# Two attention layers in split fp32: first group of each layer by plain products, and another PSUM bank for the lone product A12

## The edit

Group 0 of each layer is made by four plain blocks of products (A11, A12, A21, A22 against x blocks, 512 columns wide, both k halves summed in PSUM), which need four splits of weights for each block column instead of seven. The four summed weight blocks are split later; for the second layer all the weight splits and loads are spread over other slots, and two of its four weight pairs are loaded in another order and a second time. The bias product is made by VectorE and one matmul with ones. The projection's weights are split in two halves, the first layer's in slot 0. The lone product A12 goes into the upper half of `att` bank 0, whose lower half holds a part of the scores; it went into `acc` bank 3, which the projection uses. The order within a round is changed as well.

```diff
-        chain_bank, diff_bank, side_bank = acc[:, 0, 0:HALF], acc[:, 1, 0:HALF], acc[:, 3, 0:HALF]
+        chain_bank, diff_bank, side_bank = acc[:, 0, 0:HALF], acc[:, 1, 0:HALF], att[:, 0, HALF:2 * HALF]
...
                 elif e == A12:
-                    if r >= 1:
-
-                        pe.wait_ge(side_done, r)
-                    if r >= PAIRS + 2:
-
-                        pe.wait_ge(residual_done, r - PAIRS - 1)
+
+                    pe.wait_ge(masked_done, r - PAIRS + 1)
                     bank = side_bank
...
+            def plain_product(r, kh, m):
+
+                group, j = r // PAIRS, r % PAIRS
+                e = ((A11, A12), (A21, A22))[m][kh]
+
+                pe.wait_ge(w_lo_done, w_count(group // STAGES, j, e))
...
+                tokens = slice(B11, B12 + 1, B12 - B11) if kh == 0 else slice(B21, B22 + 1, B22 - B21)
+                for kk in range(2):
+                    for i, (w, xs) in enumerate(((wqk_hi, x_hi), (wqk_hi, x_lo), (wqk_lo, x_hi))):
+                        last = nc.tensor.matmul(plain_banks(r)[m], w[:, PLACE.get(e, e), kk, P * j:P * (j + 1)],
+                                                xs[:, tokens, kk, :], start=(kh == 0 and kk == 0 and i == 0),
+                                                stop=(kh == 1 and kk == 1 and i == 2), skip_group_check=True)
...
# attend
+                if pair + 1 + PAIRS < ALL_PAIRS:
+                    pe.wait_ge(side_done, chained(pair + 2 + PAIRS))
# project
-                pe.wait_ge(side_done, min(pair + 6, ALL_PAIRS))
...
# PE, slot(k, p)
+                elif plain(k + 1):
+                    plain_product(r, 0, 0)
+                    plain_product(r, 0, 1)
+                    transpose_probs(pair - 1, k)
...
                 elif within:
-                    for e in (A11, A12, S2, S3):
+                    for e in (A11, S3, A12, S2):
                         product(r, e)
...
# DVE, before the first slot
-            for e in (T1, T2, T3, T4):
-                sum_first_x(e)
-            split_pair(0, 0, PLAIN)
-            for e in (T2, T3, T1, T4):
-                split_first_x(e)
...
+            for j in range(BLK):
+                split_pair(0, j, PLAIN)
+            transpose_x(1, range(KT))
+            for e in (T1, T2, T3, T4):
+                sum_x(e)
...
# second layer's weights, by (stage, slot)
-EARLY = {(STAGES - 1, 0): ((3, PLAIN),)}
-LATE = {(STAGES - 2, 0): ((0, PLAIN),), (STAGES - 2, 1): ((0, SUMMED), (1, PLAIN)),
-        (STAGES - 2, 2): ((1, SUMMED), (2, PLAIN)), (STAGES - 1, 0): ((2, SUMMED), (3, SUMMED))}
+LATE_V = {(STAGES - 1, 0): (0, 1)}
+LATE = {(STAGES - 2, 2): ((0, PLAIN),), (STAGES - 2, 3): ((1, PLAIN),), (STAGES - 1, 1): ((2, PLAIN), (3, PLAIN)),
+        (STAGES - 1, 2): ((0, SUMMED),), (STAGES - 1, 3): ((1, SUMMED), (2, SUMMED)), (STAGES, 2): ((3, SUMMED),)}
...
# SP: the two pairs of second-layer weights, before the first slot and now in stage 1
-            sp.wait_ge(pw_lo_done, 1)
-            sp.wait_ge(bias_mixed, 2)
-            for j in range(2):
-                load_pair(j)
...
+                    if (k, p) == (1, 0):
+
+                        sp.wait_ge(pw_lo_done, 2)
+                        sp.wait_ge(bias_mixed, 2)
+                        for j in range(2):
+                            load_pair(j)
```

More of the change, by code:

```diff
@@ L62 @@
[L62 to L73, removed]
+LAYER_ROUNDS = BLK * STAGES
@@ new lines, in plain, with x_order, x_count @@
+def plain(group):
+    return group % STAGES == 0
+def x_order(group):
+    if group == 0:
+        return B11, B12, B21, B22
+    if plain(group):
+        return B11, B21, B22, B12
+    if plain(group - 1):
+        return T2, T3, T1, T4, B11, B21, B22, B12
+    return B11, B21, T2, T3, T1, B22, T4, B12
+X_COUNT = {}
+for _group in range(2 * STAGES):
+    for _e in x_order(_group):
+        X_COUNT[_group, _e] = len(X_COUNT) + 1
+def x_count(group, e=None):
+    return X_COUNT[group, x_order(group)[-1] if e is None else e]
@@ new lines, in w_count, with plain_rounds, chained, summed_groups @@
+def w_count(layer, j, e):
+    summed = e in SUMMED
+    return 2 * BLK * BLK * layer + BLK * BLK * summed + BLK * j + (SUMMED if summed else PLAIN).index(e) + 1
+def plain_rounds(r):
+    return min(r, BLK) + min(max(r - LAYER_ROUNDS, 0), BLK)
+def chained(r):
+    return r - plain_rounds(r)
+def summed_groups(group):
+    return group - (group > 0) - (group > STAGES)
+LATE_V = {(STAGES - 1, 0): (0, 1)}
+LATE = {(STAGES - 2, 2): ((0, PLAIN),), (STAGES - 2, 3): ((1, PLAIN),), (STAGES - 1, 1): ((2, PLAIN), (3, PLAIN)),
+        (STAGES - 1, 2): ((0, SUMMED),), (STAGES - 1, 3): ((1, SUMMED), (2, SUMMED)), (STAGES, 2): ((3, SUMMED),)}
@@ L161, in build @@
         v_raw_loaded = [sem(f"v_raw_loaded{half}") for half in range(2)]
-        proj_raw_loaded = sem("proj_raw_loaded")
+        proj_raw_loaded = [sem(f"proj_raw_loaded{half}") for half in range(2)]
         mixed_raw_loaded = sem("mixed_raw_loaded")
@@ L269, in weight_source, with pair_raw_count, plain_banks @@
                 return w_sum[:, j % 2]
-            return raw_block(layer, j, *{A11: (0, 0), A12: (0, 1), A22: (1, 1), S2: (0, 0), S3: (1, 0), S4: (0, 1)}[e])
+            return raw_block(layer, j, *{A11: (0, 0), A12: (0, 1), A21: (1, 0), A22: (1, 1),
+                                         S2: (0, 0), S3: (1, 0), S4: (0, 1)}[e])
+        def pair_raw_count(j, blocks):
+            return 128 * (j // 2 + 1 + (2 if blocks is SUMMED else 0))
+        def plain_banks(r):
+            first = 2 * (r % 2) if r < BLK else 0
+            return acc[:, first, :], acc[:, first + 1, :]
         def x_source(e):
@@ L372, in stage @@
                 for p in range(PAIRS):
-                    if k == STAGES - 2 and p >= 2:
-                        sp.wait_ge(w_lo_done, SPLIT_COUNT[1, p - 2, S4])
-                        load_pair(p)
+                    if (k, p) == (1, 0):
[3 more added lines that the diff above has]
+                            load_pair(j)
+                    if (k, p) == (STAGES - 2, 3):
+                        sp.wait_ge(w_lo_done, w_count(1, 0, A22))
+                        load_second_v(0)
+                    if (k, p) == (STAGES - 1, 0):
+                        sp.wait_ge(w_lo_done, w_count(1, 1, A22))
+                        load_second_v(1)
                     if (k, p) == (STAGES - 1, 1):
-                        sp.wait_ge(w_lo_done, len(SPLIT_COUNT))
-                        for half in range(2):
-                            load_second_v(half)
+                        for j in (2, 3):
+                            sp.wait_ge(vw_lo_done, j + 1)
+                            load_pair(j)
                     if (k, p) == (STAGES - 1, 2):
-                        sp.wait_ge(vw_lo_done, 4)
-                        sp.dma_start(w_raw[:], proj_rows(1)).then_inc(proj_raw_loaded, 16)
+                        for j in (0, 1):
+                            sp.wait_ge(w_lo_done, w_count(1, j + 2, A22))
+                            load_pair(j)
+                    if (k, p) == (STAGES - 1, 3):
+                        sp.wait_ge(w_lo_done, w_count(1, 0, S4))
+                        load_pair(2)
+                    if (k, p) == (STAGES, 0):
+                        for half, j in ((1, 1), (0, 2)):
+                            sp.wait_ge(w_lo_done, w_count(1, j, S4))
+                            load_proj(1, half)
+                    if (k, p) == (STAGES, 2):
+                        sp.wait_ge(pw_lo_done, 4)
+                        load_pair(3)
                     if p == 0 and k < LAST - 1:
@@ L390, in stage @@
                                 sp.wait_ge(stored[b], 16 * (k - STAGES + 3))
-                        sp.wait_ge(x_lo_done, x_count(k + 1, T4))
+                        if plain(k + 1):
+                            sp.wait_ge(xT_ready, KT * (k + 2))
+                        else:
+                            sp.wait_ge(x_lo_done, x_count(k + 1, T4))
                         load_x_in(int(k + 2 >= STAGES), n + 2 * PAIRS)
@@ L421, in product @@
                 group, j = r // PAIRS, r % PAIRS
[L422 to L425 removed]
+                s = chained(r)
+                if plain(group - 1):
+                    pe.wait_ge(w_lo_done, w_count(group // STAGES, j, e))
                 if j == 0:
@@ L460, in product @@
                 last.then_inc({A12: side_ready, S3: diff_ready, A22: diff_ready}.get(e, chain_ready), 1)
+            def plain_product(r, kh, m):
+                group, j = r // PAIRS, r % PAIRS
+                e = ((A11, A12), (A21, A22))[m][kh]
+                pe.wait_ge(w_lo_done, w_count(group // STAGES, j, e))
+                if j == 0:
+                    for block_of_x in ((B11, B12), (B21, B22))[kh]:
+                        pe.wait_ge(x_lo_done, x_count(group, block_of_x))
+                if kh == 0 and m == 0:
+                    if group and j == 0:
+                        pe.wait_ge(chain_saved, 4 * chained(r))
```

(188 more changed lines are left out.)

251 lines of the change are left out of this document (123 added, 128 removed).

## The computation

```python
qkv = x @ Wqkv + bqkv                      # 16 heads of 32
scores = einsum('bhnd,bhmd->bhnm', q, k) / sqrt(32)
scores = where(adj + eye > 0, scores, finfo.min)
y = einsum('bhnm,bhmd->bhnd', softmax(scores), v)
x = layernorm(x + y @ Wproj + bproj)
```

## Baseline

| | before |
|---|---|
| median of three runs | 1830.59 us (1827.86 to 1833.53) |
| the profiled execution | 1832.19 us, span 1830.2 us |
| PE busy | 1769.6 us (97%) |
| DVE busy | 1484.3 us (81%) |
| ACT busy | 921.1 us (50%) |
| POOL busy | 849.7 us (46%) |
| chain that ended last: products of q and k (L457), 5376 matmuls of 256 columns | 36% of the span |
| chain that ended last: values (L479), 1488 matmuls of 512 columns | 20% of the span |
| chain that ended last: all of PE | 91% of the span |

### Its profile

How to read it: one execution, slowest core, us unless ns; L and a number is a source line. 1 busy time by engine, 2 the same in 40 slices (tenths; PEclk the granted TensorE clock), 3 DMA queues, 4 the chain that set the end, 5 groups by cost and what they waited for, 6 DMA issues and landing times.

```text
span 1830.2 us, 59063 instructions
## 1 busy us (share of the span) xinstructions
PE 1769.6 (97%) x25872; PEld 1539.8 (84%) x25872; DVE 1484.3 (81%) x2005; ACT 921.1 (50%) x1727; POOL 849.7 (46%) x799
## 2 busy tenths in 40 slices
PE   5899999999999999999899999999999999999996
PEld 4688888888888888888778888888888888888885
DVE  6588887888878888878978888888878888888887
ACT  5455454555545555545545555554555554445532
POOL 3455344555344455435633545543545553445511
PEclk9999999999999999999999999999999999999999
DMA  7321222221222221123312222212222212222111
GB/s 151 93 54 37 65 70 61 65 65 37 64 66 60 70 61 49 53 65 71 87 60 65 59 71 59 59 43 65 65 66 59 66 37 65 65 65 60 43 47 42
DMA packets 115279, 114.47 MB, mean 63 GB/s; under 512 B 7760, under 2 KB 79440, under 8 KB 115024
## 3 DMA queue, kind: packets, MB, share of 16 engines
q1 hardware_dynamic: 114384, 109.65, 23.9%
q10 hardware_dynamic: 640, 1.05, 0.3%
HBM read 77.12 MB, written 33.55 MB: 60 GB/s over the span
## 4 chain that ended last, share of the span: by engine, by line
PE 91%; DVE 4%; ACT 2%; issue 1%; DMA 1%; SPq 1%; POOL 0%; POOLq 0%; DVEq 0%; ACTq 0%
PE acc L457 36%; PE acc L479 20%; PE acc L559 19%; PE att L521 6%; PE att L508 5%; PE att L538 5%; DVE wqk_lo L877 1%; DMA x_in<-in_x 1%; DVE probs L913 0%; DVE x_res L947 0%; SPq L325 0%; DVE x_lo L870 0%; ACT x_hi L699 0%; DVE stats L950 0%; ACT probsT L734 0%
## 5 line engine op out<-in xcount | busy, mean ns | idle before, releaser
L457 PE MATMUL acc<-x_hi,wqk_hi 128*128 128x256 f32 x1792 | 542.9, 303 | 21.6 <-DVE wqk_lo L877 7.9
L457 PE MATMUL acc<-x_lo,wqk_hi 128*128 128x256 f32 x1792 | 509.3, 284 | 0.0
L457 PE MATMUL acc<-x_hi,wqk_lo 128*128 128x256 f32 x1792 | 505.6, 282 | 0.9 <-issue 0.9
L1088 POOL TENSOR_TENSOR var_eps<-mean_var,epsilon 128x1 f32<-128x1 f32 x128 | 24.5, 192 | 917.6 <-DVE mean_var L953 917.6
L715 ACT ACTIVATE partial<-acc,bias_qkv 128x256 f32<-128x256 f32 x384 | 181.4, 472 | 526.7 <-PE acc L457 525.7
L457 PEld LDWEIGHTS acc<-x_hi,wqk_hi 128*128 128x128 f32 x1792 | 340.8, 190 | 54.4 <-issue 13.8
L457 PEld LDWEIGHTS acc<-x_lo,wqk_hi 128*128 128x128 f32 x1792 | 340.8, 190 | 10.3
L457 PEld LDWEIGHTS acc<-x_hi,wqk_lo 128*128 128x128 f32 x1792 | 341.5, 191 | 0.0
L947 DVE TENSOR_TENSOR x_res<-acc,x_res 128x512 f32<-128x512 f32 x128 | 88.4, 691 | 191.3 <-PE acc L559 190.7
L729 ACT ACTIVATE v_rows<-acc 64x256 f32<-64x256 f32 x496 | 187.3, 378 | 104.8 <-PE acc L479 100.5
L921 DVE TENSOR_TENSOR probs<-probs,row_max 128x1024 f32<-128x1024 f32 x128 | 212.6, 1661 | 4.4
(11 more groups left out here) (92 smaller groups left out, 3143.4 us busy)
## 6 DMA issues: line engine op xcount, KB each, us to landing
x_res<-in_x SPq DMA_DIRECT2D x64, 256.0 KB, 2.8
hidden<-x_res SPq DMA_DIRECT2D x64, 256.0 KB, 2.2
x_in<-hidden SPq DMA_DIRECT2D x64, 256.0 KB, 5.1
x_res<-hidden SPq DMA_DIRECT2D x64, 256.0 KB, 2.7
out<-x_res SPq DMA_DIRECT2D x64, 256.0 KB, 2.3
x_in<-in_x SPq DMA_DIRECT2D x60, 256.0 KB, 5.0
w_raw<-in_L_gnn_Wqkv SPq DMA_DIRECT2D x16, 128.0 KB, 5.9
w_raw<-in_L_gnn_Wproj SPq DMA_DIRECT2D x2, 1024.0 KB, 5.5
```

What stands on the lines that cost most here:

```text
L457: last = nc.tensor.matmul(bank, w[:, e, kk, P * j:P * (j + 1)], xs[:, e, kk, :], start=(e in (A11, A12, S3) and kk == 0 and i == 0), stop= ...
```

## Timing with the edit

Change in run time: +4.7%.

| | before | changed |
|---|---|---|
| median | 1829.94 us (4 runs, 1827.86 to 1833.53) | 1915.67 us (4 runs, 1913.86 to 1918.03) |
| ratio | | 1.047 (95% interval 1.0454 to 1.0485) |
| the profiled execution: span | 1830.2 us | 1912.2 us |
| PE busy | 1769.6 us (97%) | 1786.9 us (93%) |
| DVE busy | 1484.3 us (81%) | 1502.2 us (79%) |

The kernel is 86 us slower. Part 4 of the page of the changed kernel, the chain that ended last: VectorE's mask (L1063), residual (L1097) and statistics (L1100, L1103) are in it now.

A forecast was written before the change was run, and what follows sets the result against it. The prediction took TensorE, 97% busy, to bound every slot. Its terms for wait, head and turn summed as 1830.6 + 84 - 9 - 5 = about 1900 us, range 1872 to 1917.

The forecast's parts named there:

- The wait: TensorE's A12, third product, stands still for VectorE's mask: about 0.7 us in about 120 seven-product slots, +84 us.
- The gap cannot be worked off: VectorE's residual itself waits for the projection, so TensorE's gap before A12 repeats in each slot.
- The head: Start of the kernel: group 0 needs fewer splits and no sums before its products, so pair 2 starts 9 us earlier.
- The turn between the layers: Spread splits remove most of some 13 us of TensorE waits; crowded GpSimd and plain rounds cost; net about -5 us.
- The price of the four plain rounds: 24 wide matmuls at 0.246 us against 42 at 0.123 cost up to 0.7 us in each plain round.
- "Nothing comes back" from elsewhere: The waits dropped from A12 and the projection cost nothing before, so dropping them gains nothing.
- The way to the other side: Mask in time or gap hidden by queued work; only head and turn count: about 1817 us; chance of faster 0.05.

## Looking back

### Why the prediction was right, and where its terms were off

The prediction was 1900 us, in a range of 1872 to 1917, with a chance of 0.93 that the kernel is slower; measured were 1915.67 us, 4.7% slower. The main cause is the one that it named. The lone product A12 went into the PSUM bank (PSUM is the memory into which matmuls write) that holds scores, and so waits for VectorE's mask of the same slot. With A12's bank and its waits put back alone the kernel took 1824.0 us: the wait costs 91.6 us. With the bank move and the new order of products on the old kernel it took 1922.1 us, against 1822.8 with the new order alone. With the bank kept and the mask done ahead of VectorE's statistics it took 1829.9 us: it is the wait, not the sharing. A slot below is the work of one pair of batches; the head is all before the mask of pair 2, and the turn is pairs 55 to 68, where the layers change.

Point by point:

- **The wait, about 0.7 us in each of 120 slots, +84 us: right, somewhat small.** The estimate took the mask's end minus the third product's start in the old trace (0.57 us) and added a hand-over. Measured are 0.73 us at one A12 looked at closely, and 120 waits; the whole costs 91.6 us, or 0.76 us a wait.
- **The gap cannot be worked off: right.** VectorE's residual waits for the projection, which moves with A12. Slots went from 13.6 to 14.3 us and stayed there. With A12 as fourth product of the round nearly all of that wait was gone (11.1 us left of 82.7 in the profile), but only 65 us of the time, because TensorE then waited for ScalarE's saves: 0.6 us in the last slot of each group and 0.1 us in each of the others.
- **The head, 9 us earlier at pair 2: right direction, mis-sized.** The first mask starts 13.8 us earlier, at 57.2, but slot 0 takes 20.8 us and not 15.8. It still waits for a load of x (until 71.6 us), and VectorE's split of the projection weights (2.32 us) and its part of the bias product (2.8 us) now stand behind that load. The prediction had the split there and left out the bias product. Slot 1 takes 17.9 us and not 14.4; its cause was not followed up. At pair 2 5.3 us are left of the gain. The wait for the mask is not the main reason: with the bank put back slot 0 takes 20.7 and slot 1 17.1 us, and the gain is 5.7 us.
- **The turn between the layers, net -5 us: wrong sign.** The prediction saw GpSimd crowded in two slots and still counted a gain. With the bank put back pairs 55 to 68 take 201.2 us, against 196.8 before and 194.9 in the old kernel with the new order of products: 6.3 us lost. The slots of pairs 62 and 63 take 20.6 and 23.7 us in the changed kernel, 17.6 and 17.8 before. In the slot of pair 62 GpSimd's sums of weights and then its sums of x come first. ScalarE's split of x waits for the latter, ScalarE's and VectorE's splits of weights follow, and the residual, the statistics and the next mask (978.98) come behind them. The rows are GpSimd's timeline and then the chain of waits:

```profile
960.88 1.79 POOL L1254 TENSOR_TENSOR w_sum<-w_raw 128x256 f32<-128x256 f32 x1 [0.29 <-DMA w_raw<-in_L_gnn_Wqkv]
...
965.14 1.30 POOL L1273 TENSOR_TENSOR x_in<-xT 128x512 f32<-128x512 f32 x1
...
971.25 5.20 POOL L1279 TENSOR_TENSOR x_lo<-x_in,x_hi 128x512 fp32r<-128x512 f32 x4
```

```profile
966.52 4.77 POOL x_in L1273 x3
...
971.37 0.19 ACT x_hi L833
...
973.46 0.43 ACT wqk_hi L780
...
975.24 2.16 DVE wqk_lo L1026 x3
977.40 0.61 DVE x_res L1097
```

GpSimd is in this chain from 958.53 to 971.29, 12.8 of the 20.6 us. In the slot of pair 63 the chain has no GpSimd, but the plain products, ScalarE's reads of the values and VectorE's splits, so its crowding is only a part of the loss; how the 6.3 us divide is open. The price of the four plain rounds was about right: in the traces 24 wide matmuls take 0.233 us each (12 take 2.80) and 42 narrow ones 0.12, which is 0.6 us more a round.

- **"Nothing comes back" from elsewhere: wrong.** The waits that the change dropped had indeed cost nothing: without them, and with the mask done early, four slots take 54.2 us, and with them, A12 back in its old bank, they take the same. But the new order of the products within a round, S3 ahead of A12, gives 9 us in the old kernel on its own (1822.8 against 1831.8). It takes S2 off the third place, where it waits for ScalarE's save; about 7 of the 9 us are in the regular slots. The prediction used the new order only to place A12.
- **The way to the other side, A12 never waits and 1817 us come out:** it did not happen, but the runs without the wait show what it would be, 1824 to 1830 us. Head and turn cancel (5.9 us gained, 6.3 lost, both against the old kernel with the new order) and do not give 14 us; what those runs gain comes from the order of products.

The misses have opposite signs: +8 us at the wait, +3 at the head, +11 at the turn, -9 for the order, together +13 of the 16 us between 1900 and 1916. That the forecast came so close is in part luck, since the order that it left out paid for most of the turn. These parts come from different runs; the last 3 us are not assigned.

### What to carry to other kernels

Before a tile moves into another PSUM bank, list who reads that bank, and compare in the present trace when that reader ends with when the new writer would start. Here the reader ended 0.57 us too late by the old trace, and in 120 slots that came to 91.6 us. The kernel's wait goes by the bank, though A12 and the scores have different columns of it. The Trainium skill, PSUM — Partial Sum Buffer, section on bank collisions, says that two engines on one bank and quadrant at once raise an error and that software has to guard by bank and quadrant; no run here lets them collide. Where such a wait is a little too long, try first to bring the reader forward. Here the mask ahead of two statistics instructions gave 1829.9 us, while A12 pushed back by one product gave 1851.0, since ScalarE's work hangs on A12.

### What the runs showed of the hardware that was not expected

A wait can cost time on TensorE with no idle time booked. In the old kernel the first matmul of S2, the third product of a round, started 0.13 us after the one before it and 0.22 us ahead of the next, where 0.12 is usual. Its bar is 0.39 us instead of 0.28, and its row names no releaser. The load of its weights started 0.24 us after the load before it, at 414.81, just behind the end of ScalarE's save at 414.77. The order of products that takes this wait away was worth 9 us of 1832 as a whole (ratio 0.9950), about 7 of them in the regular slots.

A stall of 0.5 us in every slot (42 of them between 200 and 800 us, 21.0 us in all) did not lower the clock. The granted clock of that stretch is 1.00, the 2.4 GHz level, as in the old kernel, and from the second matmul of A12 on the distances are about 0.12 us again.

Scores and A12 in one PSUM bank cost nothing as such, while a wait keeps their accesses apart. With the mask done early A12 stays in the bank of the scores, and four slots take 54.2 us, as with A12 in another bank.
